# Relative-bias rows moved in 3-KB pieces, and the routing, shared expert and gather of an expert-choice mixer put in another order

**Profile.** How to read it: one execution, slowest core, us unless ns; L and a number is a source line. 1 busy time by engine, 2 the same in 40 slices (tenths; PEclk the granted TensorE clock), 3 DMA queues, 4 the chain that set the end, 5 groups by cost and what they waited for, 6 DMA issues and landing times. The chain is left out here.

```text
span 357.9 us, 5960 instructions; the slowest of 8 cores (350.9 to 357.9 us)
## 1 busy us (share of the span) xinstructions
PE 295.8 (83%) x1983; PEld 221.8 (62%) x1983; DVE 192.6 (54%) x589; ACT 173.5 (48%) x378; POOL 92.4 (26%) x78
## 2 busy tenths in 40 slices
PE   7769698598889777889896978969796986999994
PEld 6247565585776456667664862415565656999973
DVE  0486685654477245555644660100339944866566
ACT  2316686462457643557754511302547967635142
POOL 2411699210300001100000000000400005999744
PEclk9598999999899999899569899969998998899998
DMA  6953079992006000089981998997003994000000
GB/s 172 314 130 93 3 188 318 336 334 65 1 0 169 24 2 1 1 236 296 242 287 51 312 341 252 313 339 179 2 1 121 307 347 168 2 0 1 2 0 30
DMA packets 27738, 53.48 MB, mean 149 GB/s; under 512 B 4154, under 2 KB 20987, under 8 KB 24892
## 3 DMA queue, kind: packets, MB, share of 16 engines
q1 hardware_dynamic: 27708, 53.10, 48.7%
HBM read 49.68 MB, written 3.41 MB: 148 GB/s over the span
## 5 line engine op out<-in xcount | busy, mean ns | idle before, releaser
L1088 POOL MEMSET a_v<- 128x1024 f32 x4 | 3.8, 952 | 178.4 <-POOLq L95 178.4
L2109 POOL TENSOR_TENSOR f_w<-ring,f_w 128x768 fp32r<-128x768 f32 x16 | 29.0, 1866 | 40.8 <-ACT f_w L1913 40.7
L1829 PE MATMUL f_ps<-f_w,f_x 128*128 128x384 f32 x192 | 37.1, 353 | 1.1 <-DVE f_x L1994 1.1
L1829 PEld LDWEIGHTS f_ps<-f_w,f_x 128*128 128x128 f32 x192 | 35.4, 200 | 1.3 <-POOL f_w L2109 1.2
L858 ACT ACTIVATE a_z<-a_z,a_nmax 128x128 f32<-128x128 f32 (+1 forms) x64 | 25.4, 477 | 1.3 <-DVE a_nmax L990 1.3
L2040 DVE SCALAR_TENSOR_TENSOR f_acc<-f_ps,f_rw,f_acc 128x384 f32<-128x384 f32 x30 | 18.1, 616 | 10.2 <-PE f_ps L1829 10.1
L986 DVE CUSTOM_DVE_ANT_0 a_z<-a_ps,a_a_matrix 128x128 f32<-128x128 f32 (+1 forms) x64 | 21.1, 387 | 1.4 <-PE a_ps L576 1.4
L663 PE MATMUL a_ps<-a_prT,a_v 128*32 128x256 f32 (+1 forms) x256 | 16.9, 385 | 5.1 <-DVE a_prT L1029 1.6
L1581 PE MATMUL moe_ps<-ring,moe_xg 128*32 128x512 f32 x128 | 17.3, 688 | 4.5 <-DMA ring<-in_ring 3.4
L645 PE MATMUL a_ps<-ident_load_ident,a_z 128*128 128x128 f32 x112 | 17.8, 296 | 3.6 <-ACT stacks_q L883 1.7
L1029 DVE COPY a_prT<-a_ps 128x384 f32<-128x384 f32 (+1 forms) x24 | 14.4, 600 | 8.7 <-PE a_ps L645 8.6
(11 more groups left out here) (376 smaller groups left out, 692.0 us busy)
## 6 DMA issues: line engine op xcount, KB each, us to landing
ring<-in_ring SPq DMA_DIRECT2D x22, 1024.0 KB, 12.8
ring<-in_ring SPq DMA_DIRECT2D x22, 512.0 KB, 13.4
a_rel<-ring SPq DMA_DIRECT2D x8, 256.0 KB, 4.8
a_bias<-a_rel SPq DMA_DIRECT2D x8, 256.0 KB, 5.6
ring<-in_f_wfcT SPq DMA_DIRECT2D x1, 1024.0 KB, 9.4
ring<-in_f_wprojT SPq DMA_DIRECT2D x1, 1024.0 KB, 11.7
a_rel<-ring SPq DMA_DIRECT2D x8, 128.0 KB, 3.8
a_bias<-a_rel SPq DMA_DIRECT2D x8, 128.0 KB, 4.4
```

What stands on the lines that cost most here:

```text
L1829: last = nc.tensor.matmul(ps[:, bank_of[n], 0:QKV], x_parts[a][:, k, s * P:(s + 1) * P], w_parts[b][:, e % SLOTS, k, :], start=(k + i == 0 ...
L2109: nc.gpsimd.tensor_tensor(w_parts[1][:, e % SLOTS, :, :], wqkv(e), w_parts[0][:, e % SLOTS, :, :].bitcast(F32), ALU.subtract)\
```

**Old kernel.**

- median of 2 timed executions: 358.38 us (354.98 and 361.77)
- profiled execution, its time: 359.67 us
- its span on the slowest core (core 2; all: 350.9 to 357.9): 357.9 us
- TensorE busy: 295.8 us, 83%
- VectorE, ScalarE busy: 192.6 us (54%), 173.5 us (48%)
- GpSimd busy: 92.4 us, 26%
- mean granted TensorE clock, core 2; all cores: 0.920; 0.920 to 0.954
- moved by DMA: 53.48 MB, 149 GB/s over the span
- GpSimd's largest group (last stage), 128x768 multiply: 1866 ns each

**Reference program.**

```python
def _L2_attn_ref(x, Wq, bq, Wk, bk, Wv, bv, Wo, bo, rel_key):
    ...
    q = split_heads(x @ Wq + bq)
    k = split_heads(x @ Wk + bk)
    v = split_heads(x @ Wv + bv)
    scores = jnp.einsum('bhid,bhjd->bhij', q, k)
    rel = jnp.einsum('bhid,pd->bhip', q, rel_key)
    rel_idx = jnp.clip(j - i + p - 1, 0, p - 1)
    bias = jnp.take_along_axis(rel, jnp.broadcast_to(rel_idx[None, None], (b, h, s, s)), axis=3)
    causal = j <= i
    logits = jnp.where(causal[None, None], (scores + bias) * scale, -jnp.inf)
    attn = jax.nn.softmax(logits, axis=-1)
    ...

def _L2_ffn_ref(hidden_states, gate_w, Wg, Wu, Wd, Ws_g, Ws_u, Ws_d):
    ...
    logits = jnp.einsum('bsd,ed->bse', hidden_states, gate_w)
    scores = jax.nn.softmax(logits, axis=-1).transpose(0, 2, 1)
    topk_w, topk_idx = jax.lax.top_k(scores, cap)          # 16 experts take 32 tokens each
    x_tok = jnp.take_along_axis(hidden_states[:, None, :, :], topk_idx[..., None], axis=2)
    g = jnp.einsum('becd,efd->becf', x_tok, Wg)
    u = jnp.einsum('becd,efd->becf', x_tok, Wu)
    h = jax.nn.gelu(g, approximate=False) * u
    eo = jnp.einsum('becf,edf->becd', h, Wd) * topk_w[..., None]
    ...
    gs = jnp.einsum('bsd,fd->bsf', hidden_states, Ws_g)
    us = jnp.einsum('bsd,fd->bsf', hidden_states, Ws_u)
    shared = jnp.einsum('bsf,df->bsd', jax.nn.gelu(gs, approximate=False) * us, Ws_d)
    return out + shared
```

**Modification.** In the attention each unit's 768 values of a partition (two heads of 384) go to DRAM as one row of 3 KB, and come back as one row, the pitch again one element short. Before, a unit took two writes and two reads, by row tile, with a piece of 512 bytes or 1 KB for each partition, head and tile: 512 pieces in each direction, where there are 128 now. The bytes stay the same: 384 KB a unit and direction.

In the expert mixer the split of the tokens into high and low parts leaves the head of ScalarE's and VectorE's streams: ScalarE makes the high part after the first shared gelu, GpSimd the low part. ScalarE also copies the shared expert's up products from PSUM to SBUF, and GpSimd multiplies them with the gelus, which VectorE did before from PSUM. TensorE makes two of the four blocks of the shared down projection ahead of the gather and two behind it; before, all four came behind it.

```diff
@@ relative-bias attention, SyncE @@
-                        for t, n in enumerate(width):
-                            sp.dma_start(rows(u, t, [[n, P], [TS * P * S, HU], [1, n]], 0),
-                                         rel_out[u][:, :, off[t]:off[t] + n]).then_inc(rel_sent[u], 16)
+                        sp.dma_start(scratch[u], rel_out[u].rearrange("p j w -> p (j w)")).then_inc(rel_sent[u], 16)
                     if u >= LAG:
                         r = u - LAG
-                        sp.wait_ge(rel_sent[r], 16 * TS)
-                        for t, n in enumerate(width):
-                            sp.dma_start(bias[:, r, :, off[t]:off[t] + n],
-                                         rows(r, t, [[n - 1, P], [TS * P * S, HU], [1, n]], P - 1)).then_inc(bias_in[r], 16)
+                        sp.wait_ge(rel_sent[r], 16)
+
+                        skewed = bass.AP(scratch[r].tensor, scratch[r].offset + P - 1, [[HU * W - 1, P], [1, HU * W]])
+                        sp.dma_start(bias[:, r, :, :].rearrange("p j w -> p (j w)"), skewed).then_inc(bias_in[r], 16)
@@ expert mixer, TensorE @@
+            def shared_down(k):
+                pe.wait_ge(sh_ready, k + 1)
+                for s in range(TS):
+                    last = nc.tensor.matmul(ps[:, Y_BANK, s * D:(s + 1) * D], shT[:, k, s * P:(s + 1) * P], wd[:, k, :],
+                                            start=(k + s == 0), stop=False, skip_group_check=True)
+                if k == KF - 1:
+                    last.then_inc(y_done, 1)
...
             last.then_inc(slotT_done, 1)
+            shared_down(0)
+            shared_down(1)
             pe.wait_ge(xn_high, 1)
             pe.wait_ge(xn_low, 1)
             pe.wait_ge(pick_ready, 1)
...
                 last.then_inc(gather_done, 1)
-
-
-            pe.wait_ge(sh_ready, KF)
-            for k in range(KF):
-                for s in range(TS):
-                    last = nc.tensor.matmul(ps[:, Y_BANK, s * D:(s + 1) * D], shT[:, k, s * P:(s + 1) * P], wd[:, k, :],
-                                            start=(k + s == 0), stop=False, skip_group_check=True)
-            last.then_inc(y_done, 1)
+            shared_down(2)
+            shared_down(3)
@@ expert mixer, ScalarE @@
             nc.scalar.activation(warm[:, 0:1], one[:, 0:1], ACT.Exp)
-            nc.scalar.activation(xn_parts[0][:, :, :], norm.xn[:, :, :], ACT.Copy).then_inc(xn_high, 1)
             act.wait_ge(less_max, 1)
             nc.scalar.activation(sc[:, :, :], sc[:, :, :], ACT.Exp).then_inc(exp_ready, 1)
             for f in range(KF):
                 act.wait_ge(sg_done, f + 1)
-                nc.scalar.activation(sact[:, f, :], ps[:, f, 0:S], ACT.Gelu).then_inc(sgelu_ready, 1)
+                nc.scalar.activation(sact[:, f, :], ps[:, f, 0:S], ACT.Gelu)
+                nc.scalar.activation(shared_up[:, f, :], ps[:, f, S:2 * S], ACT.Copy).then_inc(shared_read, 1)
+                if f == 0:
+                    nc.scalar.activation(xn_parts[0][:, :, :], norm.xn[:, :, :], ACT.Copy).then_inc(xn_high, 1)
@@ expert mixer, VectorE @@
-            dve.wait_ge(xn_high, 1)
-            nc.vector.tensor_tensor(xn_parts[1][:, :, :], norm.xn[:, :, :], xn_parts[0][:, :, :].bitcast(F32), ALU.subtract).then_inc(xn_low, 1)
...
-            for f in range(KF):
-                dve.wait_ge(sgelu_ready, f + 1)
-                nc.vector.tensor_tensor(shT[:, f, :], sact[:, f, :], ps[:, f, S:2 * S], ALU.mult).then_inc(sh_ready, 1)
@@ expert mixer, GpSimd (a new stream) @@
+            for f in range(KF):
+                pool.wait_ge(shared_read, f + 1)
+                nc.gpsimd.tensor_tensor(shT[:, f, :], sact[:, f, :], shared_up[:, f, :], ALU.mult).then_inc(sh_ready, 1)
+                if f == 0:
+                    pool.wait_ge(xn_high, 1)
+                    nc.gpsimd.tensor_tensor(xn_parts[1][:, :, :], norm.xn[:, :, :], xn_parts[0][:, :, :].bitcast(F32), ALU.subtract)\
+                        .then_inc(xn_low, 1)
```

More of the change, by code:

```diff
@@ L458, in wait_piece @@
                 eng.wait_ge(piece_act, act_pieces.index(n) + 1)
-        def rows(u, t, ap, first):
-            there = scratch[u, 0, t]
-            return bass.AP(there.tensor, there.offset + first, ap)
         @block.sync
@@ L979, in maxima @@
                 if relative:
-                    dve.wait_ge(bias_in[u], 16 * TS)
+                    dve.wait_ge(bias_in[u], 16)
                 op0, op1, sign, start = (ALU.mult, ALU.max, 1.0, -BIG) if kind == "mult" else (ALU.add, ALU.min, -1.0, BIG)
@@ L1477, in expert_choice @@
         back = st.sb("back", [P, NQ, S])
+        shared_up = back
         ring.extend(st.ctx)
@@ L1491, in expert_choice @@
             "pickw_ready gather_done gather_act gather_dve back_done back_read")
-        (sg_done, sgelu_ready, sh_ready, gu_done, gelu_ready, hid_ready, ht_done, ht_read, eo_done, eo_ready, y_done) = st.sems(
-            "sg_done sgelu_ready sh_ready gu_done gelu_ready hid_ready ht_done ht_read eo_done eo_ready y_done")
+        (sg_done, shared_read, sh_ready, gu_done, gelu_ready, hid_ready, ht_done, ht_read, eo_done, eo_ready, y_done) = st.sems(
+            "sg_done shared_read sh_ready gu_done gelu_ready hid_ready ht_done ht_read eo_done eo_ready y_done")
         block = st.block()
@@ L1716, in _ @@
             nc.vector.tensor_tensor(h[:, :, :], ps[:, Y_BANK, :].rearrange("p (s d) -> p s d", s=TS), h[:, :, :], ALU.add)
+        @block.gpsimd
+        def _(pool):
+            for f in range(KF):
[5 more added lines that the diff above has]
+                        .then_inc(xn_low, 1)
 def attention_experts(nc, w, h, ident, one, ring, out, stored):
@@ L2348, in build @@
         free("f1")
-        scratch = nc.dram_tensor("a2_rel", (HEADS // 2, 2, TS, P, S), F32).ap()
+        scratch = nc.dram_tensor("a2_rel", (HEADS // 2, P, 2 * (P + S)), F32).ap()
         attention(nc, w, h, ident, one, sel, "a2", 0.25, causal=True, kind="bias", relative=True, scratch=scratch,
```

**Effect.** Change in run time: -1.4%.

The changed kernel takes 0.9855 of the time of before, 95% interval 0.9789 to 0.9922. On 359.04 us, the median before, that is 5.2 us less, with an interval of 2.8 to 7.6 us. The ratio leaves out, in both kernels, the executions in which one half of the chip's cores ran over 1% longer at a lower granted clock or whose time was over 1.5% above the kernel's fastest; over all executions the medians are 359.81 us for the changed kernel (11) and 359.04 before (10). The profiled execution spans 353.2 us on its slowest core (357.9 before).

A forecast was written before the change was run, and what follows sets the result against it. The prediction took full DMA engines, with VectorE waiting for its bias, to bound the attention, TensorE close behind. From 358.4 it took 4.5 (attention), 1.5 (mixer) and about 1 (clock): 351.4 us, 346 to 358 in 8 cases of 10.

The forecast's parts named there:

- the two places: Where the change was to act: the attention with relative bias, and the routing ahead of the expert mixer's gather.
- 6.0 us forecast: The two stages' forecast savings: 4.5 us in the attention and 1.5 us in the expert mixer.
- The forecast gave this stage 4.5 us: Attention: most of VectorE's 6.9 us wait for the bias goes; counted 4.5 us, with TensorE's own work close behind.
- a little for the half-speed clock: After the attention's unit loop: a little of the clock loss, granted 0.62 in 172 to 189 us, included in 4.5 us.
- bytes move faster in larger pieces: Attention's relative bias: the same 6.3 MB in 3-KB pieces should cost about a fifth less DMA time.
- the number of transfers, which the prediction mentioned without a price: Attention: SyncE issues half as many transfers; no time was given for it.
- The gather was to start 0.5 us earlier: Expert mixer: the low half, 0.69 us, leaves VectorE's routing chain, so the gather comes 0.5 us earlier.
- gate_up was to start 2.0 us earlier: Expert mixer: half of the 3.61 us shared down projection moves into TensorE's idle 1.70 us; gate_up near 212.5, not 214.55.
- 0.5 us was set aside for expert weights that arrive no earlier: Expert mixer: DMA is nearly full at the weights' refill, so about 0.5 us of gate_up's 2.0 may be lost, leaving 1.5.
- 1 us was hoped for from the clock on the slowest core: Whole kernel: about 1 us for clock that isn't lost on the slowest core.
- GpSimd's products were ready in time: Expert mixer: GpSimd's multiplies, 0.6 us each, run beside TensorE's projections and should be ready before they are needed.

**Why the prediction was right on the whole, and where its terms missed.**

The forecast was 351.4 us from 358.4, 7.0 us less; measured are 5.2 us less (ratio 0.9855, 0.9789 to 0.9922). The direction and the two places were right, and four steps were off. That the two stages together come out so near, 6.0 us forecast and 6.3 measured, is partly luck: the gather came later and not earlier, and what TensorE did behind it gained more than was forecast.

**The main cause is the relative bias's way through DRAM.** With the 3-KB rows alone put into the old kernel the time fell by 4.7 us (ratio 0.9869, 0.9820 to 0.9919); with the mixer's new order alone it was 0.9975 (0.9914 to 1.0035). In the attention VectorE's wait for the bias fell from a mean of 7.4 to 2.3 us over the eight cores, the unit loop from 19.2 to 16.0 us, and the whole attention from 42.1 to 38.1. The unit loop runs from unit 0's first addition of the bias to unit 7's. The forecast gave this stage 4.5 us; it was worth 4.0. The loop gave 3.2 of it, less than the 5.1 us taken off the wait, because TensorE stands right behind: on core 2 it was busy for 15.10 us of a loop of 15.10 (length, busy us of TensorE, its loads, VectorE, ScalarE, GpSimd, clock, DMA share, GB/s), and on every core for 93% or more, where it was 80.5 to 99.5% before.

```profile
165.30:180.40 15.10, 15.10 (x138) 11.95 (x137) 11.50 (x63) 12.66 (x35) 0.00 (x0) 1.00 0.94 307
```

The clock had little part in the loop: on the three cores that held full clock in it before (granted 1.00) it took 18.4 us, on the six that did after 15.5, nearly the whole difference. Behind the loop the forecast counted a little for the half-speed clock, and that came: the rest of the attention took 13.1 to 13.5 us on three cores granted 0.87 to 0.89 before and 12.3 on all cores after, at full clock, which is 0.4 us in the mean.

**The reason given for it was half of it.** The step was that bytes move faster in larger pieces, and so the same bytes cost a fifth less DMA time, priced by weight loads at 374 GB/s per busy share. From the first write's issue to the last read's (the stream) it was 22.1 us before and 18.5 after, a sixth less; in it the rate per busy share rose from about 273 to 329 GB/s. One transfer a unit and direction, varied in its pieces, took 18.5 to 19.2 us with 3 KB, 19.05 with 1.5 KB and 21.7 with 512 bytes. So the small pieces cost, and beyond 1.5 KB no gain shows. But 1.5-KB pieces in two transfers took 20.7: the number of transfers, which the prediction mentioned without a price, counts for 1.6 us by itself. How the 3.5 us that the change took off divide between size and number is open: 512 bytes against 1.5 KB cost 2.6 us and the second transfer 1.6, more than 3.5 together, and the kernel with 512-byte pieces has only those, while half of the pieces of before had 1 KB. The Trainium skill ("DMA: Bandwidth & Descriptors", Specifications) puts the least size for line rate at 512 bytes. These runs differ from it: in the stream 512-byte pieces kept the DMA engines at a share of 0.98 and moved 257 GB/s, while the changed kernel's 3-KB pieces moved 298 at 0.91 (means over the cores).

**Half-height transfers are no way to keep the pieces large.** With 3-KB pieces in two transfers of 64 partitions all was lost again: 22.5 us of stream, a loop of 19.8. SyncE was then the likely limit: it issued 32 transfers of 0.58 to 0.62 us (medians of the cores) and waited only 1.9 us of the 22.5 in gaps of over 0.1 us, where it waited 4.3 before and 11.9 after the change, and the DMA share in the loop was 0.89. The Trainium skill ("DMA: Bandwidth & Descriptors", Rules for kernel authors) advises against two transfers to disjoint halves of the partitions. The trace agrees, 22.5 us against 18.5 to 19.2 with one.

**The gather was to start 0.5 us earlier, as the low half of the tokens leaves VectorE's routing chain; it started 0.46 us later**, counted from the mixer's normalization (14.76 us against 14.30). On cores with full clock up to the gather it did come earlier, 13.2 us against 13.9. Two things worked against it. First, VectorE's chain did get shorter, but TensorE, in order, finishes the first shared block ahead of the transposes of the scores, and at a low clock that takes longer than VectorE's chain. From the router to the transposed scores it took 4.28 us before and 3.11 after on cores granted full clock there; on four cores of the changed kernel granted 0.64 it took 4.80. Six of eight cores were granted 0.64 or less in that stretch after, three of eight 0.69 or less before. Such a core is core 2 of the changed kernel, here from the mixer's normalization to the transposed scores; then the same for core 0, granted full clock (window, engines' busy us, clock, DMA share, GB/s):

```profile
192.70:200.40 7.70, 6.59 (x23) 5.41 (x24) 2.09 (x8) 3.59 (x6) 0.00 (x0) 0.56 0.91 281
```

```profile
187.40:192.30 4.90, 3.86 (x23) 3.21 (x24) 2.05 (x8) 3.41 (x6) 0.00 (x0) 1.00 1.00 405
```

The same work took 7.7 and 4.9 us. Whether the new order makes the low clock more frequent there is open: it was low on 8 of 16 cores (granted 0.69 or less) in the two kernels with the old order and on 47 of 64 in the eight with the new one, from one trace of each.

Second, GpSimd held VectorE up. The comparison ahead of the ranks took 0.28 us on all cores before and 0.77 on all after, where it meets a multiply of GpSimd (timeline; core 2 of the kernel before, then core 0 of the changed one):

```profile
205.59 0.28 DVE L1687 TENSOR_SCALAR moe_hT<-moe_hT 16x256 f32<-16x256 f32 x1
```

```profile
196.51 0.72 POOL L1719 TENSOR_TENSOR moe_shT<-moe_sact,moe_back 128x256 f32<-128x256 f32 x1 [0.86 <-ACT moe_back L1640]
196.60 0.77 DVE L1687 TENSOR_SCALAR moe_hT<-moe_hT 16x256 f32<-16x256 f32 x1
```

It ends at 197.37, just behind GpSimd's end at 197.23. From the transposed scores to the gather the mean went from 7.80 to 8.27 us. With GpSimd's third and fourth multiplies held until the ranks were ready, the comparison was 0.28 us again, but the building of `pick` took 1.94 us in place of 1.29, and the stretch 8.43 us. The Trainium skill ("SBUF — State Buffer", Who interferes with whom) has it that VectorE and GpSimd share one pair of ports as an exclusive lock, for tensor_scalar in a two-port mode and for VectorE instructions with two SBUF inputs. Both cases agree with the trace, the comparison (0.77 us for 0.28) and `pick` (1.94 for 1.29).

**The shared down projection gave more than forecast.** gate_up was to start 2.0 us earlier, 0.5 of it by the earlier gather, so about 1.5 us were left for the two down blocks moved ahead of the gather. Counted from the normalization gate_up started 2.3 us earlier, though the gather was late: from the gather to the first gate_up it was 6.48 us before and 3.73 after, 2.75 us. At full clock the move is worth 1.7 us (5.46 against 3.73). The rest is clock: behind the idle 1.7 us ahead of the gather, some cores lost it and took 7.1 us (granted 0.76 in the stretch): nine of 24 cores in the three kernels with all four blocks behind the gather, and none of 56 in the seven with two blocks ahead of it. With only these blocks put back behind the gather the front of the mixer took 20.6 us, against 20.8 in the kernel before and 18.5 after: so the mixer's gain goes with this move. What routing first gives at full clock is the 1.2 us less the 0.5 us of GpSimd's interference, the 0.7 us above; in the means it didn't show. In the whole time the mixer's gain isn't told from nothing either: with its new order alone the time was 0.9 us less, within an interval from 3.1 less to 1.3 more.

**0.5 us was set aside for expert weights that arrive no earlier, and 1 us was hoped for from the clock on the slowest core.** Neither shows. From the first gate_up to the fourth it took 21.92 us before and 21.97 after: the refills were asked for earlier by as much as everything else. But between the ten kernels this stretch varies from 21.2 to 22.2 us, so a loss of 0.5 us can't be told. The stages that changed saved 6.3 us in the mean of the cores (4.0 and 2.3), within the interval of the timed 5.2, and the interval is too wide to say where the last 1.1 us went. For 1 us more on the slowest core no run speaks: in the two traces the slowest core's span fell by 4.7 us (357.9 to 353.2), the mean of all cores' by 6.4 (354.7 to 348.3). The clock did give something within the stages, 0.4 us behind the unit loop and about 1 us behind the gather, and took back about 1 us between router and transposed scores.

GpSimd's products were ready in time, as forecast, though each took 0.72 to 0.89 us and not 0.6: TensorE's down blocks never waited for them.

**What to carry to other kernels.**

When a small tile goes through DRAM and back within a loop, use one transfer for all 128 partitions with pieces of 1.5 KB or more; count the transfers as well as the bytes, and don't split by partitions: the split gave the whole gain back. Put work that is ready into the gap ahead of a matmul that waits: it fills the gap, and here it kept the clock for what follows (none of 56 cores lost it, against nine of 24). Before giving work to GpSimd beside a critical chain on VectorE, look at which instructions of the chain it would meet, and compare stages by their own marks on every core, since the ends of single cores differ by more than such a change.

**What the runs showed of the hardware.**

- The issue of one transfer on SyncE took at least 0.32 us for a plain row of each of 128 partitions (in the changed kernel, by the cores' medians, 0.32 us for reads and 0.39 to 0.46 for writes), at least 0.36 us where the pattern had one dimension more, and at least 0.44 us, 0.58 to 0.62 in the median, for rows of 64 partitions, though it had half the bytes.
- At 1.5 and at 3 KB a piece the stream took the same time, 19.05 and 18.5 to 19.2 us for 6.3 MB with one transfer a unit and direction; at 512 bytes it took 21.7.
- A comparison of 16 partitions x 256 on VectorE was drawn out from 0.28 to 0.77 us by a multiply of GpSimd of 0.72 us, and two instructions of 128x512 with two inputs in SBUF from 1.29 to 1.94 us by two such multiplies.
